# GRU and int8 feed-forward: initial loads regrouped, token biases copied on chip, weight sums moved between engines and steps

**Profile.** How to read it: one execution, slowest core, us unless ns; L and a number is a source line. 1 busy time by engine, 2 the same in 40 slices (tenths; PEclk the granted TensorE clock), 3 DMA queues, 4 the chain that set the end, 5 groups by cost and what they waited for, 6 DMA issues and landing times.

```text
span 661.8 us, 10610 instructions
## 1 busy us (share of the span) xinstructions
PE 647.1 (98%) x3423; PEld 365.4 (55%) x3454; DVE 507.4 (77%) x1107; ACT 150.1 (23%) x334; POOL 301.5 (46%) x367
## 2 busy tenths in 40 slices
PE   8998999999999999999999999999999999999996
PEld 4654555655655655555655655655555655655543
DVE  6778778787787787778787787787778787786676
ACT  6413212121121312213121121312213121111111
POOL 1774435543544635435543544635435543532224
PEclk9999999999999999999999999999999999999999
DMA  9920111021111102111021111102011021121111
GB/s 285 324 67 0 33 33 49 17 63 32 32 48 47 48 16 62 33 32 48 16 63 32 32 48 47 48 16 63 32 32 48 16 63 32 33 64 33 33 32 49
DMA packets 21424, 34.69 MB, mean 52 GB/s; under 512 B 3232, under 2 KB 6688, under 8 KB 21408
## 3 DMA queue, kind: packets, MB, share of 16 engines
q1 hardware_dynamic: 21248, 34.29, 18.2%
q10 hardware_dynamic: 160, 0.20, 0.1%
HBM read 26.08 MB, written 8.39 MB: 52 GB/s over the span
## 4 chain that ended last, share of the span: by engine, by line
PE 91%; DVE 3%; POOL 2%; issue 1%; DMA 1%; SPq 1%; ACT 1%; DVEq 0%; POOLq 0%
PE ps_rz L914 34%; PE ps_gi_rz L1017 20%; PE ps_n L921 16%; PE ps_gi_n L1017 9%; PE ps_ffn L938 4%; PE ps_gi_d L1017 3%; PE ps_hT L901 2%; PE ps_gi_rz L893 2%; PE ps_hT L930 1%; DMA wih<-W_ih 1%; PE ps_gi_n L893 1%; PE ps_gi_rz L945 1%; DVE gi L589 1%; SPq L278 1%; DVE wih_lo L574 0%
## 5 line engine op out<-in xcount | busy, mean ns | idle before, releaser
L914 PE MATMUL ps_rz<-whh,hT 128*64 128x512 f32 x1024 | 233.9, 599 | 0.0
L439 POOL TENSOR_TENSOR zh<-rz,h 128x256 f32<-128x256 f32 x64 | 46.8, 731 | 313.5 <-ACT rz L526 313.5
L914 PEld LDWEIGHTS ps_rz<-whh,hT 128*64 128x64 f32 x1024 | 67.8, 136 | 133.1 <-issue 110.1
L921 PE MATMUL ps_n<-whh,hT 128*64 128x256 f32 x1024 | 121.4, 379 | 0.0
L921 PEld LDWEIGHTS ps_n<-whh,hT 128*64 128x64 f32 x1024 | 73.5, 137 | 64.3 <-issue 36.6
L526 ACT ACTIVATE rz<-ps_rz 128x512 f32<-128x512 f32 x64 | 38.2, 597 | 249.4 <-DVE ps_rz L822 249.4
L822 DVE TENSOR_TENSOR ps_rz<-ps_rz,gi 128x512 f32<-128x512 f32 x64 | 44.8, 699 | 46.5 <-PE ps_rz L914 46.5
L488 ACT ACTIVATE hT<-ps_hT 128x256 f32<-128x256 f32 x64 | 24.6, 384 | 122.7 <-PE ps_hT L901 122.7
L1017 PE MATMUL ps_gi_rz<-wih_hi,x_hi 128*128 128x512 f32 x112 | 49.9, 446 | 0.0
L532 ACT ACTIVATE ps_n<-ps_n 128x256 f32<-128x256 f32 x64 | 23.6, 368 | 112.2 <-DVE ps_n L840 112.2
L363 POOL TENSOR_TENSOR x_lo<-x_raw,x_hi 128x512 fp32r<-128x512 f32 x31 | 40.0, 1290 | 11.4 <-ACT x_hi L477 11.4
(11 more groups left out here) (165 smaller groups left out, 1089.1 us busy)
## 6 DMA issues: line engine op xcount, KB each, us to landing
x_raw<-x_cols SPq DMA_DIRECT2D x31, 256.0 KB, 2.6
x_tok<-x SPq DMA_DIRECT2D x62, 128.0 KB, 2.6
out<-y_tok SPq DMA_DIRECT2D x61, 128.0 KB, 2.3
wih<-W_ih SPq DMA_DIRECT2D x12, 256.0 KB, 4.9
whh<-W_hh SPq DMA_DIRECT2D x4, 512.0 KB, 7.9
whh<-W_hh SPq DMA_DIRECT2D x4, 256.0 KB, 9.7
wih<-b_ih SPq DMA_DIRECT2D x2, 256.0 KB, 3.8
wih<-b_hh SPq DMA_DIRECT2D x2, 256.0 KB, 4.7
```

What stands on the lines that cost most here:

```text
L439: pool.tensor_tensor(zh[:], rz[:, HALF:RZ], h[:, s % 2], ALU.mult).then_inc(zh_ready, 1)
L914: last = pe.matmul(ps_rz[half * B:(half + 1) * B, :], hT[:, slot, 2 * j + kh], whh[:, k, half * RZ:(half + 1) * RZ], start=(i == 0), stop= ...
L921: last = pe.matmul(ps_n[half * B:(half + 1) * B, 0:HALF], hT[:, slot, 2 * j + kh], whh[:, k, N0 + half * HALF:N0 + (half + 1) * HALF], sta ...
```

**Timings so far.**

| | us |
|---|---|
| median of 3 runs | 666.28 (665.08 to 666.3) |
| the profiled execution | 663.7 |
| its span in the trace | 661.8 |
| busy: TensorE matmul / weight load | 647.1 / 365.4 |
| busy: VectorE / GpSimd / ScalarE | 507.4 / 301.5 / 150.1 |

**Computes.**

```python
def cell(h, x):
    gi = x @ W_ih + b_ih
    gh = h @ W_hh + b_hh
    i_r, i_z, i_n = jnp.split(gi, 3, axis=-1)
    h_r, h_z, h_n = jnp.split(gh, 3, axis=-1)
    r = jax.nn.sigmoid(i_r + h_r)
    z = jax.nn.sigmoid(i_z + h_z)
    n = jnp.tanh(i_n + r * h_n)
    return (1.0 - z) * n + z * h          # the state, and what the FFN gets
...
q, in_scale = per_token_quant_int8(h)
acc = jnp.einsum('bsk,nk->bsn', q, weight, preferred_element_type=jnp.int32)
out = x + (acc * in_scale * w_scale[:, 0] + bias).astype(jnp.float16)
```

**Patch.** h and the biases come as one transfer each over 128 partitions, from arrays that the host has laid out; the four broadcast transfers of the token biases are gone, and ScalarE copies them from the summed bias tile. The raw W_ih tile is laid out by gate columns, and W_hh is split into two tiles with two transfers for its n part in place of four. SyncE waits for one more W_ih piece before W_hh. GpSimd adds the biases ahead of the T sums and makes the low part of T3; T4 is made in step 1 in place of step 2, T2's high part after step 0's tanh, and T1's low part in step 3 in place of step 2.

```diff
@@ sync
             sp.wait_ge(wih_loaded[4], 16)
-            for half in range(2):
-                sp.dma_start(h[half * B:(half + 1) * B, 0], cond[:, half * HALF:(half + 1) * HALF]
-                             ).then_inc(h0_loaded, 16)
-            for vec, tile in ((b_ih, bias_rzn), (b_hh, bias_hh)):
-                gates = vec.rearrange("(a g h c) -> h a g c", a=1, g=3, h=2)
-                for half in range(2):
-                    sp.dma_start(tile[half * B:(half + 1) * B].rearrange("p (g c) -> p g c", g=3),
-                                 gates[half].broadcast_to([B, 3, HALF])).then_inc(biases_loaded, 16)
+            sp.dma_start(h[:, 0], h0[:]).then_inc(h0_loaded, 16)
+            sp.dma_start(bias_rows[:].rearrange("p v c -> p (v c)"),
+                         biases.rearrange("h (a c) -> h a c", a=1).broadcast_to([2, B, 6 * HALF])).then_inc(biases_loaded, 16)
+            sp.wait_ge(wih_loaded[5], 16)
+            for i in range(K):
+                sp.dma_start(whh_rz[:, i], W_hh_rz[:, i * N0:(i + 1) * N0]).then_inc(whh_rz_loaded[i], 16)
             for j in range(2):
-                for k in (j, 2 + j):
-                    sp.dma_start(whh[:, k, 0:N0], W_hh[k * P:(k + 1) * P, 0:N0]).then_inc(whh_rz_loaded[k], 16)
-            for j in range(2):
-                for k in (j, 2 + j):
-                    sp.dma_start(whh[:, k, N0:], W_hh[k * P:(k + 1) * P, N0:]).then_inc(whh_n_loaded[k], 16)
+                sp.dma_start(whh_n[:, 2 * j:2 * j + 2].rearrange("p k n -> p (k n)"),
+                             W_hh_n[:, 2 * j * RZ:(2 * j + 2) * RZ]).then_inc(whh_n_loaded[j], 16)
...
-                if isinstance(trip, int) and trip == 0:
-                    sp.wait_ge(t_lo_ready, 1)
-                    for vec, tiles in ((b_ih, (bias_first, bias_step)), (b_hh, (u2, u2_step))):
-                        gates = vec.rearrange("(a g h c) -> h a g c", a=1, g=3, h=2)
-                        for half in range(2):
-                            sp.dma_start(tiles[half].rearrange("p (g c) -> p g c", g=2),
-                                         gates[half][:, 0:2].broadcast_to([P, 2, HALF])).then_inc(tok_biases_loaded, 16)
@@ gpsimd
-            def add_tok_biases():
-                pool.wait_ge(tok_biases_loaded, 64)
-                pool.tensor_tensor(bias_first, bias_first, u2, ALU.add).then_inc(tok_bias_sums, 1)
-                pool.tensor_tensor(bias_step, bias_step, u2_step, ALU.add).then_inc(tok_bias_sums, 1)
-                pool.wait_ge(tok_bias_sums, 2)
-                pool.tensor_tensor(bias_step, bias_step, bias_first, ALU.subtract).then_inc(tok_biases_ready, 1)
-
             split_x_lo(1, 1)
-            pool.wait_ge(wih_lo_ready, 3 * K)
-            make_t(T3)
-            pool.wait_ge(biases_loaded, 64)
+            pool.wait_ge(biases_loaded, 16)
             pool.tensor_tensor(bias_rzn[:, 0:RZ], bias_rzn[:, 0:RZ], bias_hh[:, 0:RZ], ALU.add
                                ).then_inc(biases_ready, 1)
+            pool.wait_ge(wih_lo_ready, len(PIECES))
+            make_t(T3)
             make_t(T1)
             pool.wait_ge(t_ready, 2)
             make_t(T2)
+            pool.wait_ge(t_hi_ready, 1)
+            pool.tensor_tensor(t_lo[:, T3], t_raw[T3], t_hi[:, T3].bitcast(F32), ALU.subtract).then_inc(t_lo_ready, 1)
...
                     split_s_lo(S2, 4 * trip + 4)
+                    if isinstance(trip, int) and trip == 0:
+                        pool.wait_ge(tok_biases_copied, 4)
+                        pool.tensor_tensor(bias_step, bias_step, bias_first, ALU.subtract).then_inc(tok_biases_ready, 1)
                 elif s == 1:
-                    if isinstance(trip, int) and trip == 0:
-                        add_tok_biases()
                     split_x_lo(2 * trip + 3, 1)
                     split_s_lo(S1, 4 * trip + 4)
-                elif s == 2:
-                    split_s_lo(S4, 4 * trip + 4)
                     if isinstance(trip, int) and trip == 0:
                         pool.wait_ge(t_ready, 3)
                         make_t(T4)
+                elif s == 2:
+                    split_s_lo(S4, 4 * trip + 4)
@@ scalar
             split_t_hi(T3, 1)
+            act.wait_ge(biases_ready, 1)
+            for half, tile in enumerate((bias_first, bias_step)):
+                for rows in HEADS:
+                    act.activation(tile[rows], bias_rzn[HEADS[half], 0:RZ], ACT.Copy).then_inc(tok_biases_copied, 1)
             split_t_hi(T1, 2)
-            split_t_hi(T2, 3)
...
                     act.activation(gate, gate, ACT.Tanh).then_inc(n_ready, 1)
+                    if is_step(t, 0):
+                        split_t_hi(T2, 3)
...
-                    elif is_step(t, 2):
+                    elif is_step(t, 1):
                         split_t_hi(T4, 4)
@@ vector
                         take_gi(PLAIN - 1, 1, 0)
-                        split_t_lo(T3, 1)
...
                     make_u3(trip)
-                    if isinstance(trip, int) and trip == 0:
-                        split_t_lo(T1, 2)
                 else:
                     take_n(ps_gi[1], 0, n1_done, trip + 1, n1_taken)
                     take_c11(trip)
                     if isinstance(trip, int) and trip == 0:
+                        split_t_lo(T1, 2)
                         split_t_lo(T4, 4)
@@ host
+        "h0": np.ascontiguousarray(np.asarray(cond_2048).reshape(b, 2, d // 2).transpose(1, 0, 2)).reshape(2 * b, -1),
+        "W_ih": by_partition(*gate_columns(L0_cond_W_ih)),
+        "W_hh_rz": np.ascontiguousarray(np.concatenate([hh0, hh1], axis=2).transpose(1, 0, 2)).reshape(128, -1),
+        "W_hh_n": by_partition(hhn),
+        "biases": np.concatenate([gate_halves(L0_cond_b_ih), gate_halves(L0_cond_b_hh)], axis=1),
```

More of the change, by code:

```diff
@@ L4, with gru_int8_kernel @@
 from concourse import mybir
-def gru_int8_kernel(nc, x_cols, x, cond, W_ih, W_hh, b_ih, b_hh, weight_t, w_scale, ffn_bias, out):
+def gru_int8_kernel(nc, x_cols, x, h0, W_ih, W_hh_rz, W_hh_n, biases, weight_t, w_scale, ffn_bias, out):
     F32, F32R = mybir.dt.float32, mybir.dt.float32r
@@ L25, in gru_int8_kernel @@
     PLAIN = 2
+    PIECES = [(k, i) for k in range(K) for i in range(3)]
     RING = BODY
@@ L40, in sem @@
             return ctx.enter_context(nc.semaphore(name))
-        whh = sb("whh", [P, K, G])
-        wih = sb("wih", [P, K, G])
+        whh_rz = sb("whh_rz", [P, K, N0])
+        whh_n = sb("whh_n", [P, K, RZ])
+        wih = sb("wih", [P, 3, K, RZ])
         wih_hi = sb("wih_hi", [P, K, G], F32R)
@@ L48, in gru_int8_kernel @@
         ffn_w = sb("ffn_w", [P, K, D], BF16)
-        bias_rzn = sb("bias_rzn", [P, 3 * HALF])
-        bias_hh = sb("bias_hh", [P, 3 * HALF])
+        bias_rows = sb("bias_rows", [P, 2, 3 * HALF])
+        bias_rzn, bias_hh = bias_rows[:, 0], bias_rows[:, 1]
         bias_hn = bias_hh[:, RZ:]
@@ L61, in gru_int8_kernel @@
         s_lo = sb("s_lo", [P, 4, 2, P], F32R)
-        b11, b12 = wih[:, 0:2, 0:RZ], wih[:, 0:2, RZ:N0]
-        b21, b22 = wih[:, 2:4, 0:RZ], wih[:, 2:4, RZ:N0]
+        b11, b12 = wih[:, 0, 0:2], wih[:, 1, 0:2]
+        b21, b22 = wih[:, 0, 2:4], wih[:, 1, 2:4]
         T1, T2, T3, T4 = range(4)
-        t_raw = [b11, b22, wih[:, 0:2, N0:], b21]
+        t_raw = [b11, b22, wih[:, 2, 0:2], b21]
         S1, S2, S3, S4 = range(4)
-        s_raw = [wih[:, i // 2, RZ + (i % 2) * HALF:RZ + (i % 2 + 1) * HALF].rearrange("p (c n) -> p c n", c=2)
+        s_raw = [wih[:, 1, i // 2, (i % 2) * HALF:(i % 2 + 1) * HALF].rearrange("p (c n) -> p c n", c=2)
                  for i in range(4)]
-        bias_first, bias_step = wih[:, 0, N0:], wih[:, 1, N0:]
+        bias_first, bias_step = wih[:, 2, 2], wih[:, 2, 3]
         p1_sum = sb("p1_sum", [P, RZ])[:]
-        u2, u2_step = wih[:, 2, N0:], wih[:, 3, N0:]
+        u2, u2_step = wih[:, 2, 0], wih[:, 2, 1]
         u3, v = u2, u2_step
[L76 to L81, removed]
+        tail_x = wih[:, 0, 0].rearrange("p (i c) -> p i c", i=2)
+        tail_y = wih[:, 0, 1].rearrange("p (i c) -> p i c", i=2)
+        tail_rounded = wih[:, 0, 2].rearrange("p (i c) -> p i c", i=2)
+        tail_clipped, tail_acc = wih[:, 0, 3, 0:HALF], wih[:, 0, 3, HALF:]
+        tail_scaled, wscale_half = wih[:, 2, 2, 0:HALF], wih[:, 2, 2, HALF:]
+        fbias_half = wih[:, 2, 3, 0:HALF]
         x_raw = sb("x_raw", [P, 2, K, P])
@@ L125, in gru_int8_kernel @@
         gate = ps_n[:, HALF:]
-        wih_loaded = [sem(f"wih_loaded{piece}") for piece in range(3 * K)]
-        whh_rz_loaded = [sem(f"whh_rz_loaded{k}") for k in range(K)]
-        whh_n_loaded = [sem(f"whh_n_loaded{k}") for k in range(K)]
+        wih_loaded = [sem(f"wih_loaded{piece}") for piece in range(len(PIECES))]
+        whh_rz_loaded = [sem(f"whh_rz_loaded{i}") for i in range(K)]
+        whh_n_loaded = [sem(f"whh_n_loaded{j}") for j in range(2)]
         biases_loaded, h0_loaded = sem("biases_loaded"), sem("h0_loaded")
@@ L167, in gru_int8_kernel @@
```

(83 more changed lines are left out.)

**Forecast.** The prediction took TensorE, busy for 98% of the span, to bound the kernel. Closing the 1.92 us hole in step 2, plus perhaps 0.1 us at step 0, took 666.28 less 2.0 to 664.3 us; range 662.9 to 665.6.

**Outcome.** Change in run time: +2.2%.

The changed kernel takes 679.4 us (678.93 to 679.82, 6 runs) where the kernel before takes 664.92 us beside it (663.52 to 666.3, 6 runs). The ratio is 1.0215, with a 95% interval of 1.0199 to 1.023: about 2% slower, some 14.5 us, where about 2 us less had been forecast. The profiled execution has a span of 677.5 us against 661.8 us.

A forecast was written before the change was run, and what follows sets the result against it.

The forecast's parts named there:

- a hole of TensorE's stream: Idle time between TensorE's products; TensorE is busy 98% of the span, so prologue changes were to pay only there.
- a hole of 1.92 us: TensorE idle from the step-2 fill's end near 49.96 to the transpose at 51.88, awaiting VectorE's h; forecast to close.
- the u2_step wait: VectorE's wait for GpSimd's u2_step before step 2's gate sums; forecast to fall from 1.66 to about 1.3 us.
- the slack that the prediction saw: In step 2, h was to come about 2.8 us earlier, more than the idle 1.92 us; the other 0.9 us is slack.
- step 0 would gain perhaps 0.1 us: Small extra gain claimed at step 0, perhaps 0.1 us, on top of the 1.92 us at step 2.
- the removed transfers off the path: Claim that all transfers the change removes lie off the path; no size was given.
- The way to the other side: At the start, earlier W_hh slows the last W_ih pieces, delaying first products some 2.6 us: 666.9 us; no separate chance.
- the 2.0 forecast: Total gain in us taken off 666.28: the 1.92 us idle time before step 2's transpose plus perhaps 0.1 at step 0.

**Why the prediction was wrong.**

The main cause of the 2% loss is one transfer: the biases, 768 KB as a broadcast whose outermost dimension is the two halves, ran on two of the 16 DMA engines. It was issued at 9.46 us and landed at 34.8 us, and from 30 to 32 us the trace shows a DMA share of 0.12 and 51 GB/s with all compute engines waiting. With the biases in two transfers of 64 partitions the kernel took 664.49 us in place of 679.4; with this transfer alone put into the kernel before, that kernel took 679.74 us beside 665.37.

Two chains hang on it. W_hh was issued behind it, and TensorE waited 12.80 us for it before step 0. And without the biases VectorE can add no gate sums, and GpSimd, which works in order, makes neither the T sums nor what h of step 0 needs. The second chain set the time: h of step 0 reached TensorE 12.81 us after the biases' sum started. It was 12.81 us again with the bias transfer over four outer rows, where TensorE waited 8.65 us for W_hh, and 12.80 us with W_hh issued first, where it did not wait for W_hh at all. That last kernel took 685.28 us, so the late biases suffice by themselves.

Point by point:

- That a change of the prologue pays only in a hole of TensorE's stream: this held in step 2. The stretch from h of step 1 to h of step 2 fell from 12.00 to 10.01 us, against a hole of 1.92 us forecast to close, and in the four variants of the changed kernel it was 9.96 to 10.12 us.
- That the u2_step wait would fall from 1.66 to about 1.3 us: it did not. It was 2.17 us after, since GpSimd makes T4 ahead of u2_step; the slack that the prediction saw (2.8 us earlier against a hole of 1.92) covered it.
- That step 0 would gain perhaps 0.1 us: it lost 16.17 us. This is the step that failed. The prediction called the removed transfers off the path and gave the transfers that replace them no price at all. It saw that there are fewer transfers and did not read the shape of the broadcast: two outer rows, so two engines. At the 49 to 51 GB/s that the trace shows at a share of 0.12, 768 KB would take some 16 us, an estimate. From issue to landing it took 25.4 us; up to 28 us other transfers were moving too (shares of 0.63 and more), and how much of the two engines' time they took was not measured.
- The way to the other side that was named, W_hh taking bandwidth from the last W_ih pieces and 2.6 us lost, was not it. The first products did end 0.95 us later than before; the other runs with the new W_ih layout show 0.6 to 1.5 us, the one other run with the old layout 0.4. That is one execution each, and the cause was not tried. No run shows the 2.6 us.

The Trainium skill, "DMA: Bandwidth & Descriptors", section "Why a DMA increments its semaphore by 16 and not by 1", says that the number of engines is the largest one up to 16 that divides the slowest dimension larger than 1 on both sides, and "Rules for kernel authors" there warns of a small leading dimension of a broadcast. By that rule the merged transfer gets two engines, and the trace agrees: a share of 0.12 with an outermost dimension of 2, and 0.26 with 4.

The rest of the change gains once this transfer is spread: with the 128 bias rows laid out by the host, still one transfer, the kernel took 662.28 us against 665.37 us, ratio 0.9953 (0.9936 to 0.9969), 3.1 us against the 2.0 forecast, of which the two traces show 1.6 us by the end of step 3. With two broadcast halves it was 0.9989 (0.9977 to 1.0001), no clear gain: there TensorE still waits 0.55 us for h of step 0, as the biases land 1.8 us later.

**What to carry to other kernels.**

Before merging transfers, read the outermost dimension of the merged one. Here the source's decided over how many of the 16 DMA engines the bytes spread, and bytes and issue counts do not show it. In a trace a DMA share that stays at 2/16 or 4/16 while engines wait is the sign of it, and whatever is queued behind such a transfer is late as well: the first four parts of W_hh landed a median 25.5 us after their issue, and 10.4 us with the biases in two halves.

**What the runs showed of the hardware that was not expected.**

- A few loaded DMA engines hold up the issuing queue too. SyncE's first four W_hh issues took 8.00 us behind the two-engine transfer and 2.11 us with the biases in two halves. Behind the four-engine transfer they took 1.85 us, but a later issue, of the FFN weights, took 9.41 us by itself. The mechanism was not tried. Timeline of SyncE, after and then with two halves:

```profile
9.46 0.71 SPq L286 DMA_DIRECT2D bias_rows<-biases  x1
10.22 8.00 SPq L290 DMA_DIRECT2D whh_rz<-W_hh_rz  x4
```

```profile
11.03 2.11 SPq L291 DMA_DIRECT2D whh_rz<-W_hh_rz  x4
```

- Reading the same bias rows 64 times is slower even on all engines (DMA shares of 1.06 and 1.01 from 14 to 18 us): 189 to 266 GB/s while the halves are broadcast, 379 to 440 GB/s over the same time where the host has repeated the rows.
- A wait can cost more than its length. TensorE's granted clock fell to 0.50, its lower level of 1.2 GHz, after it had been idle since 23.1 us, and step 0's 16 products then took 5.69 us in place of 3.65. In the changed kernel this did not delay h, which waited for GpSimd longer. With W_hh issued first the slow clock met step 1 instead, with nothing to hide it: that step took 11.94 us in place of 9.37.
